# Pair 0 of a two-layer conditional matmul kernel as eight products, and rows of B loaded by four DMAs

## The chip, the cores and the metric

The kernel runs on one core of a Trainium2 chip. Its time is the device time in microseconds (us), the median over runs. A profiled execution has a span, from the first to the last instruction, and a time of its own. The engines are TensorE (PE; its weight loads are PEld), VectorE (DVE), ScalarE (ACT), GpSimd (POOL) and SyncE (SP), which issues nearly all transfers here. TensorE has a granted clock, shown as a share of full speed.

## The reference

```python
# x: (128, 128, 1024) f32: batch, channel, time
w = weights[conditions]                        # (128, 128, 128), one matrix per batch
x = x + einsum('bct,bcd->bdt', x, w)           # layer 0
H = einsum('btd,od->bto', x, W)                # layer 1, W is 1024 x 1024
xa = einsum('btd,brd->btr', x, A[adapter])     # rank 16, one of 8 adapters per batch
delta = einsum('btr,bor->bto', xa, Bm[adapter]) * scalings[adapter]
return x + H + delta
```

Both layers are linear and the second acts on the time axis, so the kernel applies W, with the identity added, first, adds the low-rank part, and multiplies by the layer-0 matrix (identity added) last. Every f32 operand is split into a high part, rounded to the fast f32 form that TensorE takes, and a low part; a product is three matmuls: high x high, high x low, low x high.

## The kernel before

The 128 batches form 64 pairs. The left matrix of a pair has two row blocks (the two batches, 128 rows each) and two column halves of 512 time steps; the right one is W cut into four quarters B11, B12, B21, B22 of 512 x 512. Strassen's method in Winograd's form needs seven products of such blocks: `product(0)` to `product(6)` in the PE block's `step`, each of four 128-deep slices with three matmuls, 84 matmuls of 128x512 per pair. Four of the left operands are sums of x blocks, made on GpSimd (`left_sums`, L629 to L640), and four of the right operands are sums of quarters, made once on VectorE (`right_sum`, L505: T1, T2, T3, N4). `w_high` on ScalarE (L380) and `w_low` on VectorE (L500) split each right operand, `x_high` (L391) and `x_low` (L509) each left one.

Beside the products a pair has an xa product (L275, 32 small matmuls), four low-rank products (`low_rank`, L281) with the rows of B in `b_sel`, and four finals of three matmuls (L289 to L291) with the layer-0 matrix. The results of the products stay in PSUM banks `a_ps` (two, by pair parity), `b_ps` and `c_ps`; `take_m1`, `take_m5`, `take_u2` copy three of them to SBUF, `z_sum` adds, `z_high` and `z_low` split, `out_copy` writes the final result to SBUF, and SP stores it.

Every engine has its own order of work, written by hand, with semaphores between them; pairs 0 and 1 are written out, a loop runs over the rest, two pairs at a time. TensorE takes product 0 with the final Z12 of the pair before in its middle, xa, product 1 with final Z21, products 2 and 3, the low-rank products into `c_ps` (`b_sel[0]`) and `a_ps` (`b_sel[1]`), product 4, product 5 with final Z11, a low-rank into `b_ps` (`lr12_done`), one into `a_ps`, and product 6 with final Z22. Each engine makes the operands of pair p+1 in between.

At the start SP loads B11, the 1 MB of x for pair 0, the indices, B12, the rows of A, B22, B (`b_raw`), the scalings, B21 and the layer-0 matrices. Product s of pair 0 waits for the right operand s, a whole 128x2048 tile (`w_lo_ready`, s + 1). GpSimd scales B and splits it and its difference of halves in three turns (L666 to L677), and SP writes the six parts to DRAM (`b_scratch`, L201); from there each pair's two adapters are read, each row block four times over (four groups of 32 partitions), by one DMA per `b_sel` of 512 KB with the broadcast of four as its outermost dimension:

```python
rows.rearrange("a v r o -> a (v r) o").to_broadcast([4, 2 * R, O])
```

In a step SP loads `b_sel[0]` for the next pair after `lr12_done`, then waits for the Z11 copy and stores it, then waits for product 6 and loads `b_sel[1]`. After that it reads the next indices, stores Z22, loads x of pair p+2 and the rows of A, stores Z12 and Z21, and loads the layer-0 matrices.

Of the kernel before, what the change touches and what calls it, by code (L numbers as in the profile page):

```python
# [8 lines left out]
ALU = mybir.AluOpType  # L9

P = 128
HALF = 512
# [4 lines left out]
def bass_cond_then_lora(nc: bass.Bass, x_t, cond, adapter, cond_w, w_t, a_t, b_t, scalings, out):  # L17

# [21 lines left out]
    with ExitStack() as ctx:  # L40
# [32 lines left out]
        x_raw = (x_raw0[:, :, :], arena[:, 0:2 * K * C].rearrange("p (b t) -> p b t", b=2))  # L73
        out_sb = [arena[:, 2048 + 512 * c:2048 + 512 * (c + 1)] for c in range(4)]
        b_raw = arena[:, 0:1024]

        B12, B11, B22, B21 = (arena[:, 1024 + 2048 * q:1024 + 2048 * (q + 1)] for q in range(4))
        T1 = T2 = B11
        T3 = B12
        N4 = B21  # L80
        RIGHT = (B11, T1, T2, B21, T3, B22, N4)

# [4 lines left out]

        a_ps = [psum(f"a_ps{s}") for s in range(2)]
        b_ps = psum("b_ps")
        c_ps = psum("c_ps")  # L90
# [5 lines left out]
        idx_loaded = sem("idx_loaded")  # L96
        x_loaded = [sem(f"x_loaded{s}") for s in range(2)]
# [3 lines left out]
        w_loaded = [sem(f"w_loaded{q}") for q in range(4)]  # L101
# [11 lines left out]
        b_scaled = sem("b_scaled")  # L113
# [5 lines left out]
        x_lo_ready = sem("x_lo_ready")  # L119
        prod_done = sem("prod_done")  # L120
# [4 lines left out]
        lr12_done = sem("lr12_done")  # L125
        m1_ready = sem("m1_ready")
# [16 lines left out]
        def _(sp):  # L143
# [21 lines left out]
            def load_b(adapters, j):  # L165
                rows = b_scratch[bass.ds(adapters[j], 1), :, :, j * HALF:j * HALF + O]
# [12 lines left out]
            def load_w(q, dst, k0, o0):  # L179
                sp.dma_start(dst.rearrange("p (k o) -> p k o", k=KH),  # L180
                             w_t[k0 * P:(k0 + KH) * P, o0:o0 + HALF].rearrange("(k p) o -> p k o", p=P)
                             ).then_inc(w_loaded[q], 16)

            load_w(0, B11, 0, 0)
            load_x(0, 0)
            sp.dma_start(adapter_sb[:, :], adapter).then_inc(idx_loaded, 16)
            sp.dma_start(cond_sb[:, :], cond).then_inc(idx_loaded, 16)
            load_w(1, B12, 0, HALF)
# [3 lines left out]
            load_w(2, B22, KH, HALF)  # L192
            sp.dma_start(b_raw, b_t).then_inc(b_loaded, 16)
            sp.dma_start(scal[:, :], scalings).then_inc(scal_loaded, 16)
            load_w(3, B21, KH, 0)
            load_wc(conds)

            for c in range(3):
                for v, ready in enumerate((b_hi_ready, b_lo_ready)):
                    sp.wait_ge(ready, c + 1)  # L200
                    sp.dma_start(b_scratch[:, v, :, c * HALF:(c + 1) * HALF],  # L201
                                 z_parts[c % 2][:, v, :].bitcast(F32)).then_inc(b_saved, 16)
# [4 lines left out]
            sp.wait_ge(w_lo_ready, 5)  # L207
            load_x(1, 1)

            def step(p, slot, first=False, loads_x=True, loads=True):  # L210
                if loads:
                    conds, adapters = picks(p + 1)
                row = held(2 * p)
                if not first:
                    before, before1 = held(2 * p - 2), held(2 * p - 1)
                    sp.wait_ge(out_act_ready, 2 * p)
                    store(before1, Z22)
                if loads_x:
                    sp.wait_ge(x_lo_ready, 7 * p + 7)
# [6 lines left out]
                if not first:  # L226
                    sp.wait_ge(out_dve_ready, 2 * p)
                    store(before, Z12)
                    store(before1, Z21)
# [11 lines left out]
            step(0, 0, first=True)  # L241
            step(1, 1)
            with sp.Fori(1, NP // 2 - 1) as i:
                step(2 * i, 0)
                step(2 * i + 1, 1)
            step(NP - 2, 0, loads_x=False)
            step(NP - 1, 1, loads_x=False, loads=False)
# [11 lines left out]
        def _(pe):  # L259
# [9 lines left out]
            def xa_product(p, slot, nth):  # L269
                pe.wait_ge(x_loaded[slot], 16 * (nth + 1))  # L270
# [22 lines left out]
            def step(p, slot, nth, first=False, second=False):  # L293
                def product(s, mid=None):
                    pe.wait_ge(x_lo_ready, 7 * p + s + 1)
                    if first:
                        pe.wait_ge(w_lo_ready, s + 1)
                    for k in range(KH):
                        mm = product_step(s, slot, k)
# [4 lines left out]

                def final_z12():
                    if not first:
                        pe.wait_ge(out_act_ready, 2 * p - 1)
                        final(p - 1, Z12)

                def final_z21():  # L310
                    if not first:
                        pe.wait_ge(out_act_ready, 2 * p)
                        final(p - 1, Z21)

                def final_z11():
                    pe.wait_ge(wc_lo_ready, p + 1)
                    if not first:
                        pe.wait_ge(out_dve_ready, 2 * p - 1)
                    final(p, Z11)

                def final_z22():
                    if not first:
                        pe.wait_ge(out_dve_ready, 2 * p)
                    final(p, Z22)


                if not first and not second:
# [3 lines left out]
                if not first:  # L331
                    pe.wait_ge(xa_lo_ready, 2 * p)
                xa_product(p, slot, nth)

                if not first:
                    pe.wait_ge(z_sum_ready, 3 * p)
# [7 lines left out]
                pe.wait_ge(b_sel_loaded[0], 16 * (p + 1))  # L344
# [3 lines left out]
                pe.wait_ge(b_sel_loaded[1], 16 * (p + 1))  # L348
                low_rank(a_ps[slot], 1, 0)
# [7 lines left out]
                low_rank(a_ps[slot], 1, 1)  # L357
                product(6, final_z22)

            step(0, 0, 0, first=True)  # L360
            step(1, 1, 0, second=True)
            with pe.Fori(1, NP // 2) as i:
                step(2 * i, 0, i)
                step(2 * i + 1, 1, i)
# [7 lines left out]
        def _(act):  # L372
            def w_high(s):
                if s in (0, 5):
                    act.wait_ge(eye_added, 1 if s == 0 else 2)
                elif s == 3:
                    act.wait_ge(w_loaded[3], 16)
                else:
                    act.wait_ge(t_ready, {1: 1, 2: 2, 4: 3, 6: 4}[s])
                nc.scalar.copy(w_parts[s][:, 0, :, :].rearrange("p k o -> p (k o)"), RIGHT[s]  # L380
                               ).then_inc(w_hi_ready, 1)

            def x_high(s, p, slot, nth, fresh=False):

                if not fresh:
                    act.wait_ge(prod_done, 7 * p - 6 + s)
                if s in (0, 3, 6):
                    act.wait_ge(x_loaded[slot], 16 * (nth + 1))
                else:
                    act.wait_ge(sum_ready, 4 * p + {1: 1, 2: 2, 4: 3, 5: 4}[s])  # L390
                nc.scalar.copy(x_hi[s][:, :], left(s, slot)).then_inc(x_hi_ready, 1)  # L391

            def z_high(p, c, slot, fresh=False):
                if c == Z21:
                    act.wait_ge(prod_done, 7 * p + 7)
                else:
                    act.wait_ge(z_sum_ready, 3 * p + c + 1)
                if not fresh:
                    act.wait_ge(final_done, 4 * p + c - 1)
                else:  # L400
                    act.wait_ge(b_saved, 96)
                src = (m1, m5, u2, a_ps[slot])[c]
                nc.scalar.copy(z_parts[c % 2][:, 0, :], src[:, :]).then_inc(z_hi_ready, 1)  # L403

            def out_copy(p, c, fresh=False):
                act.wait_ge(final_done, 4 * p + c + 1)
                if not fresh:
                    act.wait_ge(stored[c], 16 * p)
                else:
                    act.wait_ge(w_lo_ready, 7)  # L410
                nc.scalar.copy(out_sb[c], out_ps[c % 2][:, :]).then_inc(out_act_ready, 1)

            def take_m1(p, slot):
                act.wait_ge(prod_done, 7 * p + 1)
                nc.scalar.copy(m1[:, :], a_ps[slot][:, :]).then_inc(m1_ready, 1)

            def take_m5(p):
                act.wait_ge(prod_done, 7 * p + 2)
                nc.scalar.copy(m5[:, :], b_ps[:, :]).then_inc(m5_ready, 1)  # L419

            def take_u2(p, slot):
                act.wait_ge(prod_done, 7 * p + 3)
                nc.scalar.copy(u2[:, :], a_ps[slot][:, :]).then_inc(u2_ready, 1)
# [11 lines left out]


            for s in range(3):
                w_high(s)
                x_high(s, 0, 0, 0, fresh=True)
            take_m1(0, 0)  # L440
            xa_high(0)
            w_high(3)
            x_high(3, 0, 0, 0, fresh=True)
            take_m5(0)
            w_high(4)
            x_high(4, 0, 0, 0, fresh=True)
            wc_high(0, first=True)
            take_u2(0, 0)
            w_high(5)
# [278 lines left out]
```

## Time and profile before

| | us |
|---|---|
| median of 3 runs | 1627.97 |
| lowest, highest | 1624.23, 1633.49 |
| profiled execution | 1634.84 |
| its span | 1633.0 |
| TensorE busy | 1556.8 (95%) |
| VectorE, ScalarE, GpSimd busy | 902.1, 627.8, 522.1 |
| mean granted clock of TensorE | 0.988 |

A busy share is an average over the span; what bounds a stretch is read from the waits in it. The chain that ended last is followed back from the end: at each step to what released an instruction, or to the one before it on its engine. The DMA share is the mean over the core's 16 DMA engines, so 0.25 can be four engines at work all the time.

### The profile page before, as it was taken

What the parts mean: (1) busy time and instruction counts of PE and PEld (TensorE: products, weight loads), DVE (VectorE), ACT (ScalarE), POOL (GpSimd) and SP (SyncE); (2) the same over time, 40 slices, a digit from 0 to 9 for tenths busy, and PEclk for the clock granted to TensorE, in tenths of its full rate; (3) what the DMA queues carried; (4) which work ended last, traced back from release to release, by engine and by line L of the source; (5) the groups of instructions that cost most, each with busy time, mean ns of one, the idle gap of its engine ahead of it and who ended that gap; (6) DMA issues with size and microseconds to landing.
All of it is one profiled execution on the core that took longest, in us unless ns stands there. A gap on an engine that the chain in (4) does not pass through costs nothing.

```text
span 1633.0 us, 28238 instructions
## 1 busy us (share of the span) xinstructions
PE 1556.8 (95%) x8448; PEld 1252.9 (77%) x8448; DVE 902.1 (55%) x1163; ACT 627.8 (38%) x1224; POOL 522.1 (32%) x470
## 2 busy tenths in 40 slices
PE   3689999999999999999999999999999999999999
PEld 2478777787877877887787787788788777787887
DVE  6546546456556555556555465555556555555553
ACT  3334334343344333343343343343333333333342
POOL 8323323233233233233233233233233233233230
PEclk9799999999999999999999999999999999999999
DMA  5454454454554544554554544544544544544542
GB/s 183 117 151 136 138 160 130 132 150 128 156 150 129 154 140 135 159 145 132 156 148 127 157 136 136 163 139 135 160 142 134 158 138 136 160 140 135 158 144 81
DMA packets 111264, 232.95 MB, mean 143 GB/s; under 512 B 10003, under 2 KB 42773, under 8 KB 111253
## 3 DMA queue, kind: packets, MB, share of 16 engines
q1 hardware_dynamic: 111252, 232.82, 49.3%
q8 instruction: 4, 0.07, 0.0%
q14 instruction: 8, 0.06, 0.0%
HBM read 164.10 MB, written 68.68 MB: 143 GB/s over the span
## 4 chain that ended last, share of the span: by engine, by line
PE 62%; DMA 35%; POOL 1%; issue 1%; SPq 1%; DVE 0%; ACT 0%; DVEq 0%; POOLq 0%
DMA b_sel<-b_scratch 34%; PE a_ps L264 30%; PE b_ps L264 15%; PE c_ps L264 4%; PE a_ps L281 3%; PE out_ps L289 2%; PE out_ps L291 2%; PE out_ps L290 2%; PE xa_ps L275 2%; PE b_ps L281 1%; DMA b_scratch<-z_parts 1%; DMA cond_sb<-cond_dram 0%; POOL z_parts L677 0%; DMA arena<-w_t_dram 0%; PE c_ps L281 0%
## 5 line engine op out<-in xcount | busy, mean ns | idle before, releaser
L264 PE MATMUL a_ps<-w_parts,x_hi 128*128 128x512 f32 x2048 | 637.9, 393 | 18.3 <-DVE x_lo L509 18.3
L264 PEld LDWEIGHTS a_ps<-w_parts,x_hi 128*128 128x128 f32 x2048 | 387.6, 189 | 97.7 <-DVE x_lo L509 19.0
L264 PE MATMUL a_ps<-w_parts,x_lo 128*128 128x512 f32 x1024 | 401.4, 392 | 0.0
L264 PE MATMUL b_ps<-w_parts,x_hi 128*128 128x512 f32 x1024 | 324.5, 398 | 3.5 <-DVE x_lo L509 3.5
L509 DVE TENSOR_TENSOR x_lo<-x_sum,x_hi 128x512 fp32r<-128x512 f32 x256 | 252.1, 985 | 131.2 <-ACT x_hi L391 131.2
L645 POOL TENSOR_TENSOR wc_raw<-wc_raw,ident 128x128 f32<-128x128 f32 x128 | 63.5, 515 | 594.5 <-DMA wc_raw<-cond_w_dram 594.5
L264 PEld LDWEIGHTS b_ps<-w_parts,x_hi 128*128 128x128 f32 x1024 | 188.0, 188 | 52.2 <-issue 12.5
L264 PEld LDWEIGHTS a_ps<-w_parts,x_lo 128*128 128x128 f32 x1024 | 194.4, 190 | 41.2
L403 ACT CAST z_parts<-m 128x512 fp32r<-128x512 f32 x128 | 79.5, 621 | 337.2 <-DVE m L523 337.2
L264 PE MATMUL b_ps<-w_parts,x_lo 128*128 128x512 f32 x512 | 199.9, 390 | 0.0
L650 POOL TENSOR_TENSOR wc_lo<-wc_raw,wc_hi 128x256 fp32r<-128x256 f32 x64 | 47.5, 742 | 418.9 <-ACT wc_hi L434 418.9
L523 DVE TENSOR_TENSOR m<-c_ps,m 128x512 f32<-128x512 f32 x64 | 44.3, 692 | 232.2 <-PE c_ps L281 232.2
L264 PE MATMUL c_ps<-w_parts,x_hi 128*128 128x512 f32 x512 | 158.8, 391 | 7.7 <-DVE x_lo L509 7.7
L391 ACT CAST x_hi<-x_sum 128x512 fp32r<-128x512 f32 x256 | 158.5, 620 | 0.0
L264 PEld LDWEIGHTS c_ps<-w_parts,x_hi 128*128 128x128 f32 x512 | 96.8, 189 | 28.3 <-DVE x_lo L509 8.2
L543 DVE COPY arena<-out_ps 128x512 f32<-128x512 f32 x128 | 87.6, 684 | 51.3 <-PE out_ps L291 51.3
L264 PEld LDWEIGHTS b_ps<-w_parts,x_lo 128*128 128x128 f32 x512 | 96.5, 188 | 20.8
L419 ACT COPY m<-b_ps 128x512 f32<-128x512 f32 x64 | 37.7, 589 | 191.9 <-PE b_ps L264 191.9
L530 DVE TENSOR_TENSOR z_parts<-m,z_parts 128x512 fp32r<-128x512 f32 x128 | 89.1, 696 | 27.5 <-ACT z_parts L403 27.2
L509 DVE TENSOR_TENSOR x_lo<-x_raw,x_hi 128x512 fp32r<-128x512 f32 x96 | 87.2, 908 | 30.6 <-ACT x_hi L391 29.6
L403 ACT CAST z_parts<-u 128x512 fp32r<-128x512 f32 x64 | 39.8, 622 | 164.2 <-DVE u L523 164.2
L509 DVE TENSOR_TENSOR x_lo<-arena,x_hi 128x512 fp32r<-128x512 f32 x96 | 83.9, 874 | 32.8 <-ACT x_hi L391 31.6
(55 smaller groups left out, 1953.2 us busy)
## 6 DMA issues: line engine op xcount, KB each, us to landing
b_sel<-b_scratch SPq DMA_DIRECT2D x128, 512.0 KB
out_dram<-arena SPq DMA_DIRECT2D x256, 256.0 KB, 10.1
x_raw<-x_t_dram SPq DMA_DIRECT2D x32, 1024.0 KB, 11.7
arena<-x_t_dram SPq DMA_DIRECT2D x32, 1024.0 KB, 12.0
a_sel<-a_t_dram SPq DMA_DIRECT2D x128, 128.0 KB, 8.3
wc_raw<-cond_w_dram SPq DMA_DIRECT2D x128, 64.0 KB, 5.8
arena<-w_t_dram SPq DMA_DIRECT2D x4, 1024.0 KB, 7.3
b_scratch<-z_parts SPq DMA_DIRECT2D x6, 256.0 KB
```

Of the source, the lines that this page charges most:

```text
L264: mm = nc.tensor.matmul(bank[:, :], lhs[s][:, t], w_parts[s][:, v, k, :], start=OPENS[s] and k == 0 and v == 0 and lhs is x_hi, stop=k == ...
L275: mm = nc.tensor.matmul(xa_ps[32 * g:32 * (g + 1), 0:C], a_sel[j][:, k, :], x_raw[slot][:, j, k * C:(k + 1) * C], start=kk == 0, stop=kk = ...
L281: return nc.tensor.matmul(bank[:, :], xa_t[j][:, :], b_sel[j][:, half * HALF:(half + 1) * HALF], start=False, stop=True, skip_group_check= ...
L391: nc.scalar.copy(x_hi[s][:, :], left(s, slot)).then_inc(x_hi_ready, 1)
L403: nc.scalar.copy(z_parts[c % 2][:, 0, :], src[:, :]).then_inc(z_hi_ready, 1)
L419: nc.scalar.copy(m5[:, :], b_ps[:, :]).then_inc(m5_ready, 1)
L509: nc.vector.tensor_tensor(x_lo[s][:, :], left(s, slot), x_hi[s][:, :].bitcast(F32), ALU.subtract).then_inc(x_lo_ready, 1)
L523: nc.vector.tensor_tensor(held[:, :], acc[:, :], held[:, :], ALU.add).then_inc(z_sum_ready, 1)
L530: nc.vector.tensor_tensor(z_parts[c % 2][:, 1, :], src[:, :], z_parts[c % 2][:, 0, :].bitcast(F32), ALU.subtract).then_inc(z_lo_ready, 1)
L543: nc.vector.tensor_copy(out_sb[c], out_ps[c % 2][:, :]).then_inc(out_dve_ready, 1)
L645: op = nc.gpsimd.tensor_tensor(wc_raw[:, j, :], wc_raw[:, j, :], ident[:, :], ALU.add)
L650: nc.gpsimd.tensor_tensor(wc_lo[:, :, :], wc_raw[:, :, :], wc_hi[:, :, :].bitcast(F32), ALU.subtract).then_inc(wc_lo_ready, 1)
```

## The change

Two things, in one diff.

- **Rows of B.** `load_b` issues four DMAs of 32 rows (2-dimensional, no broadcast) in place of one; the semaphore counts 64 a load. `b_sel[1]` is loaded right after `b_sel[0]`, when `lr12_done` and a new `lr1_done` (the last low-rank product of the pair) have come, ahead of the Z11 store.
- **Pair 0.** No sums of x are used for it: `first_pair` makes eight products of three raw blocks of W (B11, B21, B22) and one sum (T1 = B12 - B11), into `a_ps[0]`, `a_ps[1]`, `b_ps`, `c_ps` and a new bank `d_ps`, 96 matmuls. B11 is loaded in two halves by ScalarE's queue, x of pair 0 in four blocks of 256 KB by SP's, B21 in two halves; B22 and B12 (last) stay whole. The operands are split in pieces as they land: B11 in four, B21, B22 and T1 in two. The parts of B are made by ScalarE (`b_high`, which scales) and VectorE (`b_low`); GpSimd makes only the difference. The other sums (T2, N4, T3) are made and split later, for pair 1. Since the arena is laid out anew, x of pair 1 goes into `x_raw0` (after pair 0's split) and x of pair 2 into B22's place, after T3 (`t_ready`, 5). The loops run from pair 2 as before, with the two x slots exchanged.

The core of the diff:

```diff
-                sp.dma_start(b_sel[j][:, :].bitcast(F32),
-                             rows.rearrange("a v r o -> a (v r) o").to_broadcast([4, 2 * R, O])
-                             ).then_inc(b_sel_loaded[j], 16)
+                rows = b_scratch[bass.ds(adapters[j], 1), :, :, j * HALF:j * HALF + O].rearrange("a v r o -> (a v r) o")
+                for g in range(4):
+                    sp.dma_start(b_sel[j][32 * g:32 * (g + 1), :].bitcast(F32), rows).then_inc(b_sel_loaded[j], 16)
...
+            load_x0(0)
             sp.dma_start(adapter_sb[:, :], adapter).then_inc(idx_loaded, 16)
             sp.dma_start(cond_sb[:, :], cond).then_inc(idx_loaded, 16)
+            load_x0(1)
+            load_x0(2)
+            load_x0(3)
+            sp.dma_start(scal[:, :], scalings).then_inc(scal_loaded, 16)
+            load_w(B21[:, 0:1024], KH, 2, 0, b21_loaded[0])
             sp.wait_ge(idx_loaded, 32)
             conds, adapters = picks(0)
             load_a(adapters)
+            load_w(B21[:, 1024:2048], KH + 2, 2, 0, b21_loaded[1])
             sp.dma_start(b_raw, b_t).then_inc(b_loaded, 16)
+            load_w(B22, KH, KH, HALF, b22_loaded)
             load_wc(conds)
+            load_w(B12, 0, KH, HALF, b12_loaded)
+            sp.wait_ge(x0_lo_ready, 4)
+            sp.wait_ge(xa_done, 1)
+            load_x(1, 0)
...
                     sp.wait_ge(lr12_done, p + 1)
                     load_b(adapters, 0)
+                    sp.wait_ge(lr1_done, p + 1)
+                    load_b(adapters, 1)
                 sp.wait_ge(out_act_ready, 2 * p + 1)
                 store(row, Z11)
-                if loads:
-                    sp.wait_ge(prod_done, 7 * p + 7)
-                    load_b(adapters, 1)
...
+            def first_pair():
+                for k in range(KH):
+                    pe.wait_ge(w_lo_ready, k + 1)
...
+                    mm = first_product(a_ps[1], 0, 0, k, True)
...
+                    mm = first_product(a_ps[0], 1, 0, k, True)
...
+                xa_product(0, 0)
...
+                    first_product(c_ps, 2, 3, k, True)
...
+                    first_product(a_ps[0], 3, 3, k, False)
...
+                    mm = first_product(b_ps, 2, 5, k, True)
...
+                    mm = first_product(d_ps, 3, 5, k, True)
...
+                    mm = first_product(d_ps, 1, 1, k, False)
...
+                pe.wait_ge(b_sel_loaded[0], 64)
+                low_rank(c_ps, 0, 0).then_inc(lr11_done, 1)
+                pe.wait_ge(b_sel_loaded[1], 64)
+                low_rank(a_ps[0], 1, 0)
+                low_rank(a_ps[0], 1, 1)
+                low_rank(d_ps, 1, 0).then_inc(lr1_done, 1)
+                for k in range(KH):
+                    mm = first_product(b_ps, 0, 1, k, False)
...
+                low_rank(b_ps, 0, 1).then_inc(lr12_done, 1)
+                pe.wait_ge(wc_lo_ready, 1)
+                final(0, Z11)
+                final(0, Z22)
```

VectorE's order from B's parts to pair 1's operands is, after the change: `b_low(2)`, T1 in halves, its low part in halves, T2, `x_low` 0 and 1 of pair 1, the Z11 and Z22 sums and low parts of pair 0, the Z12 sum, `x_low(2)`, Z12's low part, the low part of T2, Z21's, `x_low(3)`, N4, an `out_copy`, `x_low(4)`, T3, `x_low` 5 and 6, `xa_low(1)`, an `out_copy`, the low parts of T3 and N4, then `x_low` 0 to 2 of pair 2 and the Z11 sum of pair 1.

## Rows read from the trace of the kernel before

**Rows 1.** The page: span, part 1 (busy us, share, instructions), part 4 (chain by engine).

```profile
span 1633.0 us, 28238 instructions
...
PE 1556.8 (95%) x8448; PEld 1252.9 (77%) x8448; DVE 902.1 (55%) x1163; ACT 627.8 (38%) x1224; POOL 522.1 (32%) x470
...
PE 62%; DMA 35%; POOL 1%; issue 1%; SPq 1%; DVE 0%; ACT 0%; DVEq 0%; POOLq 0%
```

**Rows 2.** Waits of TensorE after 140 us: total us, times, longest us.

```profile
PE a_ps L281 <- DMA b_sel<-b_scratch: 23.2, 36, 1.9
```

**Rows 3.** Timeline, xa products of pairs 2, 41, 43, 63: start us, duration us.

```profile
107.09 1.08 PE L275 MATMUL xa_ps<-x_raw,a_sel 128*32 128x128 f32 x32
...
1071.07 0.75 PE L275 MATMUL xa_ps<-arena,a_sel 128*32 128x128 f32 x20
...
1118.88 0.97 PE L275 MATMUL xa_ps<-arena,a_sel 128*32 128x128 f32 x28
...
1606.77 1.08 PE L275 MATMUL xa_ps<-arena,a_sel 128*32 128x128 f32 x32
```

**Rows 4.** Windows: us, busy of five engines, last PEclk, DMA share, GB/s.

```profile
28.00:35.00 7.00, 5.55 (x19) 3.82 (x17) 6.91 (x6) 4.69 (x6) 6.63 (x3) 0.81 0.45 135
56.00:60.00 4.00, 0.76 (x1) 0.29 (x1) 3.17 (x3) 0.62 (x1) 0.00 (x0) 0.50 0.26 104
2.60:5.10 2.50, 0.00 (x0) 0.00 (x0) 0.00 (x0) 0.00 (x0) 0.00 (x0) 1.00 1.01 387
1026.00:1030.00 4.00, 4.00 (x19) 3.34 (x18) 1.46 (x2) 1.41 (x3) 0.74 (x1) 1.00 0.97 234
```

**Rows 5.** Timeline of SP in a steady step.

```profile
1015.79 0.65 SPq L167 DMA_DIRECT2D b_sel<-b_scratch  x1
...
1019.43 0.60 SPq L167 DMA_DIRECT2D b_sel<-b_scratch  x1
```

**Rows 6.** Timeline of TensorE, the low-rank product after it; brackets: idle before.

```profile
1033.29 0.47 PE L281 MATMUL a_ps<-b_sel,xa_t 128*128 128x512 f32 x1 [0.35 <-DMA b_sel<-b_scratch]
```

**Rows 7.** Timeline from the start.

```profile
0.70 0.46 SPq L180 DMA_DIRECT2D arena<-w_t_dram  x1
...
6.05 1.69 POOL L619 TENSOR_TENSOR arena<-arena,ident 128x128 f32<-128x128 f32 x4 [4.61 <-DMA arena<-w_t_dram]
...
11.35 0.93 SPq L161 DMA_DIRECT2D a_sel<-a_t_dram  x2
...
16.99 1.22 PE L264 MATMUL a_ps<-w_parts,x_hi 128*128 128x512 f32 x2 [16.99 <-DVE x_lo L509]
...
57.44 2.28 DVE L500 TENSOR_TENSOR w_parts<-arena,w_parts 128x2048 fp32r<-128x2048 f32 x1
```

**Rows 8.** Waits of SP's queue after 140 us.

```profile
SPq L167 <- PE b_ps L281: 605.5, 60, 12.8
```

**Rows 9.** The chain that ended last, in order of time: start, us, what.

```profile
40.70 3.97 DMA b_scratch<-z_parts
45.71 15.07 DMA b_sel<-b_scratch
61.69 4.26 PE a_ps L264 x12
...
127.88 2.72 PE a_ps L264 x12
```

**Rows 10.** Groups by line, 0 to 110 us: busy us, mean ns, idle before.

```profile
L509 DVE TENSOR_TENSOR x_lo<-x_sum,x_hi 128x512 fp32r<-128x512 f32 x12 | 11.3, 952 | 2.1 <-ACT x_hi L391 2.1
...
L523 DVE TENSOR_TENSOR m<-c_ps,m 128x512 f32<-128x512 f32 x2 | 1.4, 692 | 17.9 <-PE c_ps L281 17.9
...
L391 ACT CAST x_hi<-x_sum 128x512 fp32r<-128x512 f32 x12 | 7.2, 618 | 0.0
...
L629 POOL TENSOR_TENSOR x_sum<-arena 128x512 f32<-128x512 f32 x2 | 3.0, 1513 | 19.7 <-DMA arena<-x_t_dram 19.7
```

More of the change, by code:

```diff
@@ L225, in step @@
                     load_a(adapters)
[L226 to L229, printed above, removed]
+                sp.wait_ge(out_dve_ready, 2 * p)
+                store(before, Z12)
+                store(before1, Z21)
                 if loads:
@@ L291, in final, with first_product @@
                 nc.tensor.matmul(o, wc_lo[:, j, :], zh, start=False, stop=True).then_inc(final_done, 1)
-            def step(p, slot, nth, first=False, second=False):
+            def first_product(bank, block, s, k, opens):
+                t = slice(k * C, (k + 1) * C)
+                for lhs, v in ((x_hi, 0), (x_hi, 1), (x_lo, 0)):
+                    mm = nc.tensor.matmul(bank[:, :], lhs[FIRST[block]][:, t], w_parts[s][:, v, k, :],
+                                          start=opens and k == 0 and v == 0 and lhs is x_hi, stop=False,
+                                          skip_group_check=True)
+                return mm
@@ L451, in _ @@
-            z_high(0, Z11, 0, fresh=True)
-            w_high(6)
-            x_high(6, 0, 0, 0, fresh=True)
-            z_high(0, Z22, 0, fresh=True)
-            z_high(0, Z12, 0)
-            out_copy(0, Z11, fresh=True)
-            for s in range(6):
-                x_high(s, 1, 1, 0)
-            def step(p, slot, nth, next_nth, second=False, last=False):
-                z_high(p - 1, Z21, 1 - slot)
-                out_copy(p - 1, Z22, fresh=second)
+            for h in range(2):
+                act.dma_start(B11[:, 1024 * h:1024 * (h + 1)].rearrange("p (k o) -> p k o", k=2),
+                              w_t[2 * h * P:2 * (h + 1) * P, 0:HALF].rearrange("(k p) o -> p k o", p=P)
+                              ).then_inc(b11_loaded[h], 16)
@@ new lines, in _ @@
+            nc.scalar.copy(u2[:, :], a_ps[1][:, :]).then_inc(u2_ready, 1)
+            for h in range(2):
+                act.wait_ge(t_ready, h + 1)
+                w_high(1, slice(1024 * h, 1024 * (h + 1)))
+            wc_high(0, first=True)
+            x_high(0, 1, 0, 0, second=True)
+            x_high(1, 1, 0, 0, second=True)
+            act.wait_ge(t_ready, 3)
+            w_high(2)
+            z_high(0, Z11, None, first=True)
+            z_high(0, Z22, None, first=True)
+            act.wait_ge(b_saved, 96)
@@ new lines, in _ @@
+            x_high(2, 1, 0, 0, second=True)
+            act.wait_ge(first_done, 3)
+            x_high(3, 1, 0, 0, second=True)
+            z_high(0, Z12, None, first=True)
+            out_copy(0, Z11, first=True)
+            z_high(0, Z21, a_ps[0], first=True)
+            out_copy(0, Z22, first=True)
+            act.wait_ge(first_done, 6)
+            x_high(4, 1, 0, 0, second=True)
+            x_high(5, 1, 0, 0, second=True)
+            x_high(6, 1, 0, 0, second=True)
+            take_m1(1, a_ps[1])
@@ L463, in step @@
+            x_high(5, 2, 1, 0)
+            def step(p, slot, nth, next_nth, last=False):
+                bank = a_ps[1 - slot]
+                z_high(p - 1, Z21, a_ps[slot])
+                out_copy(p - 1, Z22)
                 x_high(6, p, slot, nth)
-                take_m1(p, slot)
+                take_m1(p, bank)
                 if not last:
@@ L564, in _ @@
-            z_sum(0, Z11, 0)
-            w_low(5)
-            right_sum(N4, B21, T2)
-            x_low(5, 0, 0)
-            z_low(0, Z11, 0)
-            z_sum(0, Z22, 0)
-            dve.wait_ge(t_ready, 4)
-            w_low(6)
-            x_low(6, 0, 0)
-            z_low(0, Z22, 0)
-            z_sum(0, Z12, 0)
-            z_low(0, Z12, 0)
-            for s in range(5):
-                x_low(s, 1, 1)
-            def step(p, slot, second=False, last=False):
+            x0_low(0)
+            w_low(0, 1, slice(0, 512))
@@ new lines, in _ @@
+            for h in range(2):
+                w_low(1, 9 + h, slice(1024 * h, 1024 * (h + 1)))
+            dve.wait_ge(t_ready, 2)
+            dve.wait_ge(w_lo_ready, 10)
+            right_sum(T2, B22, T1)
+            x_low(0, 1, 0)
+            x_low(1, 1, 0)
+            z_sum(0, Z11, None, first=True)
+            z_low(0, Z11, None)
+            z_sum(0, Z22, d_ps, first=True)
+            z_low(0, Z22, None)
+            z_sum(0, Z12, None, first=True)
+            x_low(2, 1, 0)
+            z_low(0, Z12, None)
@@ L580, in step @@
+            z_sum(1, Z11, a_ps[1])
+            z_low(1, Z11, a_ps[1])
+            z_sum(1, Z22, a_ps[1])
+            x_low(3, 2, 1)
+            z_low(1, Z22, a_ps[1])
+            z_sum(1, Z12, a_ps[1])
+            x_low(4, 2, 1)
+            z_low(1, Z12, a_ps[1])
+            def step(p, slot, last=False):
+                bank = a_ps[1 - slot]
                 x_low(5, p, slot)
-                z_low(p - 1, Z21, 1 - slot)
+                z_low(p - 1, Z21, a_ps[slot])
                 x_low(6, p, slot)
-                out_copy(p - 1, Z12, fresh=second)
+                out_copy(p - 1, Z12)
```

493 lines of the change are left out of this document (296 added, 197 removed).

## The prediction, made before the changed kernel ran

> **What bounds the kernel now.** I read the page first. The span is 1633.0 us, the profiled execution 1634.84 us, so 1.84 us lie around the span. TensorE is busy for 95% of it, yet 35% of the chain that ended last is DMA [rows 1]. So TensorE is the bound, with one transfer that ends just behind it. The table of waits names it: after 140 us TensorE waited 36 times, 23.2 us in all, for `b_sel`, and for hardly anything else [rows 2].
>
> Then the starts of the xa product, one per pair, as a ruler. From pair 2 (107.09) to pair 63 (1606.77) there are 61 steps in 1499.68 us, 24.59 us each. Two steps from 1071.07 to 1118.88 took 47.81, 23.91 each [rows 3]: a step in which TensorE waits for nothing. The surplus is 0.68 us a step, 41 us over 61. It is more than the 23.2 us of waiting, because a wait also makes the next matmul longer and a long one lowers the clock (the chain has twelve matmuls in 2.72 us, or in 4.26 us after a stall [rows 9]).
>
> Why `b_sel` is late. Its second load was issued at 1019.43 and its low-rank product ran at 1033.29 after 0.35 us of waiting [rows 5, 6], 13.9 us for 512 KB. While only `b_sel` moved, the 16 DMA engines were 0.26 busy at 104 GB/s [rows 4]: four engines, as many as the broadcast has copies. So each load needs 5.0 us, the two follow one another, and then the 1 MB of x joins (share 0.97, but 234 GB/s where W alone moved at 387 [rows 4]).
>
> The rest lies at the start. The first matmul ran at 16.99 [rows 7], pair 0's low-rank product stood until 60.8 for the first `b_sel` [rows 9], and pair 2's ruler is at 107.09, where a kernel without stalls would be at about two steps.
>
> **Part 1, rows of B by four DMAs.** Removed: two issues a step; added: eight. An issue of `b_sel` takes 0.6 us, with its registers 0.65 [rows 5], so the queue works 6 x 0.65 = 3.9 us more per step. SP waited 605.5 us in 60 steps for the product after which `b_sel` is loaded [rows 8], 10.1 us a step: this hides the issues. What is queued behind them (the store of Z11, pair p+1's indices, the store of Z22, the load of x) goes out about 1 us later or not at all, and x has a whole step of reserve. `b_sel[1]` is moved ahead: it follows `b_sel[0]` at once and no longer waits for product 6 and the Z11 store. So the eight issues run from 1015.8 to 1021.0. The product that needs them would stand at 1032.9. That leaves 12 us for the last 128 KB.
>
> No row shows a transfer of 32 rows. Bounds: at W's 387 GB/s [rows 4] 128 KB last 0.34 us, so the last lands some 2.5 us after its issue, at 1023.5. If each still ran on four engines at 104 GB/s, the megabyte takes 10.1 us from about 1017.5, so 1027.6, and up to 1030 if x comes in between. Both are ahead of 1032.9, so the wait goes in both. I take the first. What is late next? In the wait-free steps nothing else held TensorE, so 23.91 is its own work. I take 23.92: 61 x (24.585 - 23.92) = 40.6 us saved. Bounds: 0 to 41.8; nothing below zero here unless SP becomes the bound (a rival).
>
> The trace has the broadcast at 0.26 and the write of `b_scratch`, whose outermost size is 8, at 0.45 of 16 engines [rows 4]. The Trainium skill (DMA: Bandwidth & Descriptors, "Why a DMA increments its semaphore by 16 and not by 1") says that the engine count is the largest number up to 16 that divides the slowest dimension of both sides; by it 32 rows use all 16, the upper of my two speeds. No run here shows that yet, and the sum is the same by either.
>
> **Part 2, the start.** Worked out along the path of the first pairs.
>
> *Landing.* The first MB of W was issued at 0.70 and used at 6.05 [rows 7]; 1 MB at 387 GB/s is 2.7 us, so 2.65 are latency. Now B11 (two halves, from ACT's queue) and x of pair 0 (four blocks, SP's) share the engines: after 1 MB, 6.0, the first half of B11 and two x blocks are there; after 2 MB, 8.7, the rest. *First matmul:* 128x128 identity 0.42 (four took 1.69 [rows 7]), ACT 128x512 0.62, VectorE 0.69 to 0.95 [rows 10]: 8.0 instead of 16.99, since only 512 columns of W need be split. The three later pieces come 1 us apart (the third waits for the second half); ACT and VectorE keep ahead of matmuls at the slow clock.
>
> *Pair 0* has eight products, 96 matmuls instead of 84: 12 x 0.227 = 2.7 us more TensorE work, no sums of x for it. First 24 matmuls: some nine at 0.43, the rest at 0.23, 8.0 to 15.1. xa product 1.08: 16.2. s3, 24 matmuls: 21.7. s5, 24: 27.1; its pieces (B21, B22) land by 16.2, and VectorE ends them at 22.6. s1 on `d_ps`: T1 waits for B12, last in the queue (19.2), but VectorE reaches it at 23.4 only, after B's low parts; two halves of T1 (1.15 each, half of the 2.28 of a whole piece [rows 7]), two of the low part: 28.2; first s1 product ends at 29.9.
>
> *The B round trip then decides.* The high and low parts of B are now made by ACT and VectorE between 17.9 and 23.4 (POOL had its last part ready at 40.7 [rows 9]). Their six writes queue behind the 1 MB of x for pair 1, which SP issues at 16.3 and which ends, behind B12, at 20.9. Writes ran at 135 GB/s [rows 4], 1.95 us for 256 KB; six: 32.6. The last was 3.97 us from issue to landing [rows 9]; with about 1 us to land, 33.6 to 34.3. Eight `b_sel` issues of 0.65: 39.5; landed 40.3 (now 60.8). Bounds: 30 if writes follow their issues (23.4 + 3.97, then 2.6 of issues), 44 if they serialize at 3.97.
>
> *To the end of pair 0.* TensorE stood from 29.9 to 38, so its clock is the lower one, as in the stall before (granted 0.50 at 56 to 60, the 1.2 GHz level, with TensorE idle ahead of it [rows 4]). Three low-rank products, twelve matmuls, one low-rank, two finals: 4 us slow, the rest fast: 47.3.
>
> *Pair 1* would be 23.9, but VectorE holds a row of work from lr12 (45.9): three steps of 0.7 [rows 10], the low part of T2 2.3, two 0.7, N4 2.3, a copy and x_low 1.4, T3 2.3: 57.7. Only then is x of pair 2 loaded into B22's place (5.35 as W [rows 7]): 63.1; two sums on POOL at 1.5 [rows 10], x_high, x_low, the Z11 sum and its parts (3.9): 70 to 71, before final Z11, half a product, and product 6. It ends near 76.4, 5 us later than without stall. The xa product stands 3.4 us into a step (twelve matmuls and a final): pair 2's ruler at 79.8 instead of 107.1, 27.3 us saved. Bounds: 70 (B early, no stall in pair 1) and 92 (writes serialized, VectorE slowed by POOL to 1.5 of its time, as x at 0.95 was beside 0.69 for a sum of the same size from PSUM [rows 10]).
>
> **Sum.** 79.8 + 61 x 23.92 (1459.1) + 26.2 (from pair 63's xa product to the end, 1633.0 - 1606.8, unchanged) = 1565.1 us of span; with 1.84 around it 1567. The profiled execution is 6.9 us above the median of the runs (1627.97). I take nothing off for that: the new time is built from steps without wait, and the waits are what I take the runs to differ in.
>
> **Rivals.** *The steps don't gain (12%).* If `b_sel` still ends last, as when 32-row reads of the same rows collide (packets of x and `b_sel` together moved at 234 GB/s), the 40.6 us stay: 1607. For it: the same bytes. Against: 12 us of reserve.
>
> *The start doesn't gain (13%).* A matmul at 8 is worth little if the B round trip, pair 1's stalls and the low clock eat it: ruler at 107, 1594. For it: most of the old start was such waits. Against: the writes begin 7 us sooner and end a chain of POOL steps.
>
> *Slower (4%): small transfers in a row.* If the four transfers of a load don't overlap but each pays issue to landing like a lone write, 3.97 us [rows 9], eight take 31.8 us from 1015.8, where 17.1 are there. From 17.1 / 8 = 2.1 us each a step grows; from (17.1 + 0.7) / 8 = 2.2 it is slower than now; at 3.97 a step is 14.7 us over 23.9, about 2480 us in all. Against: SP has no wait between the four, and two a_sel issues took 0.93 together [rows 7], so that they overlap; writes of twice the size came every 1.95 us in a row. The Trainium skill (DMA: Bandwidth & Descriptors, "Rules for kernel authors") advises one transfer of 128 partitions over two halves and coalescing small ones, with about 2.0 us fixed each ("Anatomy of one DMA"); paid in a row, an estimate from that page is eight times 2.3, 18.4 us, a step 1.3 us over the floor and 1648 in all.
>
> **Chances.** Both gains 68%, 1567 with its own range 1553 to 1583. Faster by over 0.5%, which is about what can be told from no change here: 68 + 12 + 13 = 93%; same 3% (what is left: both parts at the poor ends of their bounds); slower 4%. Range 1553 to 1599: low end from the ruler at 70 and steps of 23.90, high end from the ruler at 92 and 0.3 us left per step (18 us), which takes in the second rival.
>
> **What would show it.** The wait for `b_sel` after the start gone, the ruler at 23.9 throughout; the DMA share over 0.8 while `b_sel` moves; first matmul near 8; pair 0's low-rank at 38 to 40, pair 2's ruler near 80. It is wrong if another wait of TensorE stands in the steps, or if pair 0's low-rank comes after 50.

## The result and the profile after

The changed kernel takes 1565.89 us (median of 4 runs, 1563.99 to 1566.85); the ratio to the kernel before, which took 1630.73 us beside it, is 0.9598, with an interval of 0.9550 to 0.9646. The profiled execution took 1566.41 us with a span of 1564.6. The forecast was 1567.

The page after, parts 1 and 4, and from its part 6 the new loads (count, KB each, us from issue to landing), against [rows 1]:

```profile
span 1564.6 us, 28879 instructions
...
PE 1540.6 (98%) x8461; PEld 1254.2 (80%) x8461; DVE 869.5 (56%) x1170; ACT 629.1 (40%) x1230; POOL 469.1 (30%) x459
...
PE 95%; issue 2%; POOL 1%; DMA 1%; SPq 0%; DVE 0%; ACT 0%; POOLq 0%; ACTq 0%
...
b_sel<-b_scratch SPq DMA_DIRECT2D x512, 128.0 KB, 2.7
```

DMA had 35% of the chain that ended last; now it has 1%, and TensorE 95%. What TensorE waited for after 110 us, in the answer to [rows 2], is one final at the very end:

```profile
PE out_ps L326 <- DVE z_parts L706: 0.8, 1, 0.8
```

The ruler, xa products of pairs 1, 2, 3 and 63 (start us, duration), against [rows 3]:

```profile
48.05 1.08 PE L312 MATMUL xa_ps<-x_raw,a_sel 128*32 128x128 f32 x32
...
80.41 1.08 PE L312 MATMUL xa_ps<-arena,a_sel 128*32 128x128 f32 x32
...
104.31 1.08 PE L312 MATMUL xa_ps<-x_raw,a_sel 128*32 128x128 f32 x32
...
1538.31 1.08 PE L312 MATMUL xa_ps<-x_raw,a_sel 128*32 128x128 f32 x32
```

From pair 2 on there are 61 steps in 1457.90 us, 23.90 each, as the 23.90 between pairs 2 and 3. So 41.8 us came from the steps and 26.7 from the start (107.09 to 80.41). Pair 1 is not a clean step: 48.05 to 80.41 is 32.4 us.

Windows, against [rows 4] (us, busy of five engines, last PEclk, DMA share, GB/s): the writes of `b_scratch`, the first `b_sel`, a steady `b_sel`, and two stretches with a lowered clock:

```profile
24.00:27.00 3.00, 3.00 (x15) 2.47 (x14) 3.00 (x4) 1.07 (x2) 0.13 (x1) 1.00 0.52 203
...
33.00:36.00 3.00, 0.71 (x1) 0.23 (x1) 2.40 (x3) 2.42 (x2) 2.92 (x3) 0.86 0.93 246
...
1007.00:1010.00 3.00, 3.00 (x15) 2.49 (x14) 2.36 (x3) 1.72 (x5) 1.77 (x2) 1.00 0.99 261
...
69.00:72.50 3.50, 3.15 (x8) 2.50 (x9) 2.10 (x4) 1.14 (x2) 1.25 (x3) 0.54 0.15 37
37.00:42.00 5.00, 4.83 (x11) 3.80 (x12) 2.44 (x3) 1.85 (x4) 1.61 (x3) 0.50 0.29 80
```

`b_sel` now holds 0.99 of the 16 engines where the broadcast held 0.26 [rows 4]. Its eight transfers are through at about 1012, 5 us after the first byte, and the product that needs the last of them runs at 1022.7, some 11 us later. The writes still hold half of the engines.

The timeline of the first two pairs (start, duration, what, idle before), against [rows 7, 9]:

```profile
7.76 1.22 PE L333 MATMUL a_ps<-w_parts,x_hi 128*128 128x512 f32 x2 [7.76 <-DVE w_parts L659]
...
30.90 3.67 SPq L189 DMA_DIRECT2D b_sel<-b_scratch  x8
...
35.11 0.71 PE L318 MATMUL c_ps<-b_sel,xa_t 128*128 128x512 f32 x1 [3.84 <-DMA b_sel<-b_scratch]
...
37.17 1.22 PE L318 MATMUL a_ps<-b_sel,xa_t 128*128 128x512 f32 x2 [1.35 <-DMA b_sel<-b_scratch]
...
44.56 0.62 PE L302 MATMUL a_ps<-w_parts,x_hi 128*128 128x512 f32 x2
...
54.71 0.42 SPq L166 DMA_DIRECT2D arena<-x_t_dram  x1
...
59.61 3.31 POOL L832 TENSOR_TENSOR x_sum<-arena 128x512 f32<-128x512 f32 x1 [17.62 <-DMA arena<-x_t_dram]
...
60.78 0.50 PE L318 MATMUL a_ps<-b_sel,xa_t 128*128 128x512 f32 x1 [2.36 <-ACT u L528]
...
69.35 0.76 PE L326 MATMUL out_ps<-z_parts,wc_hi 128*128 128x512 f32 x1 [3.96 <-DVE z_parts L706]
```

Pair 0 ends at 44.56. In pair 1 TensorE stands 2.4 us for the copy u2 and 4.0 for final Z11, and after the second the granted clock is 0.54 on average over 3.5 us, mostly the 1.2 GHz level, after TensorE stood idle.

### The profile page after: what moved, and what is told of

It is laid out like the page before. It is cut to its first block, busy times and chain, and to the rows that moved or that the text cites. A ratio compares the mean times of both kernels' runs of the same rounds, so it can differ in the third digit from the quotient of the medians.

```text
span 1564.6 us, 28879 instructions
## 1 busy us (share of the span) xinstructions
PE 1540.6 (98%) x8461; PEld 1254.2 (80%) x8461; DVE 869.5 (56%) x1170; ACT 629.1 (40%) x1230; POOL 469.1 (30%) x459
## 4 chain that ended last, share of the span: by engine, by line
PE 95%; issue 2%; POOL 1%; DMA 1%; SPq 0%; DVE 0%; ACT 0%; POOLq 0%; ACTq 0%
PE a_ps L302 43%; PE b_ps L302 23%; PE c_ps L302 11%; PE xa_ps L312 4%; PE out_ps L326 4%; PE out_ps L328 4%; PE out_ps L327 4%; PE a_ps L318 2%; PE b_ps L318 1%; PE c_ps L318 1%; DMA arena<-w_t_dram 1%; POOL x_sum L832 0%; DMA cond_sb<-cond_dram 0%; POOL wc_raw L848 0%; POOL x_sum L836 0%
## 5 line engine op out<-in xcount | busy, mean ns | idle before, releaser
L302 PE MATMUL a_ps<-w_parts,x_hi 128*128 128x512 f32 x2016 | 620.6, 389 | 0.0
L302 PEld LDWEIGHTS a_ps<-w_parts,x_hi 128*128 128x128 f32 x2016 | 378.4, 188 | 78.5
L302 PE MATMUL a_ps<-w_parts,x_lo 128*128 128x512 f32 x1008 | 392.1, 389 | 0.0
L302 PE MATMUL b_ps<-w_parts,x_hi 128*128 128x512 f32 x1008 | 319.1, 398 | 0.0
L682 DVE TENSOR_TENSOR x_lo<-x_sum,x_hi 128x512 fp32r<-128x512 f32 x252 | 224.1, 889 | 129.6 <-ACT x_hi L494 129.5
L302 PEld LDWEIGHTS a_ps<-w_parts,x_lo 128*128 128x128 f32 x1008 | 189.2, 188 | 39.3
L848 POOL TENSOR_TENSOR wc_raw<-wc_raw,ident 128x128 f32<-128x128 f32 x128 | 58.3, 477 | 214.8 <-DMA wc_raw<-cond_w_dram 214.8
L706 DVE TENSOR_TENSOR z_parts<-u,z_parts 128x512 fp32r<-128x512 f32 x64 | 102.9, 1608 | 15.9 <-ACT z_parts L508 15.7
L682 DVE TENSOR_TENSOR x_lo<-x_raw,x_hi 128x512 fp32r<-128x512 f32 x96 | 78.1, 813 | 57.5 <-ACT x_hi L494 57.5
L326 PE MATMUL out_ps<-z_parts,wc_hi 128*128 128x512 f32 x256 | 100.0, 391 | 4.8 <-DVE z_parts L706 4.8
```

Source lines behind the costliest of these rows:

```text
L302: mm = nc.tensor.matmul(bank[:, :], lhs[s][:, t], w_parts[s][:, v, k, :], start=OPENS[s] and k == 0 and v == 0 and lhs is x_hi, stop=k == ...
L326: nc.tensor.matmul(o, wc_hi[:, j, :], zh, start=True, stop=False)
L682: nc.vector.tensor_tensor(x_lo[s][:, :], left(s, slot), x_hi[s][:, :].bitcast(F32), ALU.subtract).then_inc(x_lo_ready, 1)
L706: nc.vector.tensor_tensor(z_parts[c % 2][:, 1, :], src[:, :], z_parts[c % 2][:, 0, :].bitcast(F32), ALU.subtract).then_inc(z_lo_ready, 1)
L848: op = nc.gpsimd.tensor_tensor(wc_raw[:, j, :], wc_raw[:, j, :], ident[:, :], ALU.add)
```

## The experiments

The runs below were made in three groups, in which the kernel before had medians of 1627, 1638 and 1634 us. Only the third (GpSimd's low part first, both moves, and the last version) has the changed kernel beside it, at 1567.09 us; elsewhere small differences are read from the rulers of the profiled executions.

The rulers have a spread too. In six executions with the same pair 0 (the changed kernel twice, four DMAs at the old place, and the three runs that change the order of pair 1 alone) pair 1's xa product stood at 47.97 to 50.09. So a difference of less than 2 us in the start, between two executions, shows nothing by itself. The length of pair 1 is steadier: 32.3 and 32.4 us in the two executions of the changed kernel.

### One broadcast DMA at the new place

```diff
-                for g in range(4):
-                    sp.dma_start(b_sel[j][32 * g:32 * (g + 1), :].bitcast(F32), rows).then_inc(b_sel_loaded[j], 16)
+                sp.dma_start(b_sel[j][:, :].bitcast(F32),
+                             rows.rearrange("a v r o -> a (v r) o").to_broadcast([4, 2 * R, O])
+                             ).then_inc(b_sel_loaded[j], 16)
```

> The changed kernel with load_b as one broadcast DMA again, but at its new place right after lr12. Theory A (the late end of the broadcast came from two things, four engines and a late issue; either cure alone clears the steps): in the steps the two loads run on four engines at 104 GB/s, 10.1 us from about 1.8 us after the issue, so they land 12 to 14.5 us after lr12, ahead of the 17.1 us after which the product needs them: steps stay at 23.9. At the start the first b_sel takes 5 us instead of about 2 to land and the second 10, so pair 0 ends 5 to 7 us later: 1570 to 1573 us. Theory B (the sixteen engines are what clears it): the waits for b_sel come back, steps of 24.2 to 24.6, 1590 to 1612 us.

Measured: 1584.08 us (1582.20 to 1586.36). The ruler and TensorE's wait after 110 us:

```profile
89.74 1.08 PE L313 MATMUL xa_ps<-arena,a_sel 128*32 128x128 f32 x32
...
1556.93 1.08 PE L313 MATMUL xa_ps<-x_raw,a_sel 128*32 128x128 f32 x32
```

```profile
PE a_ps L319 <- DMA b_sel<-b_scratch: 3.4, 8, 1.1
```

The steps take 1467.19 / 61 = 24.05 us. So the earlier issue alone took away 32.5 of the 41.8 us; 9.3 stayed, more than A allowed and far less than B. The other 9.3 us are the start's: 89.74 instead of 80.41. A's claim that either cure alone clears the steps is wrong for this one.

The table counts 3.4 of the 9.3 us as waiting. The clock has no part in the rest, as it stayed at full speed over the steps:

```profile
110.00:1580.00 1470.00, 1465.41 (x8060) 1189.66 (x8058) 849.95 (x1096) 582.48 (x1155) 447.38 (x419) 1.00 0.50 145
```

By the starts of the matmuls, 8.7 of the 9.3 us stand at the product that waits for `b_sel[1]` and the matmul behind it, and in the kernel before 37.4 of the 41.8 us stand at the same place. So the late `b_sel` is nearly the whole surplus, and the table of waits counts too little of it. One of the eight late loads, in the chain that ended last (issue, us to landing):

```profile
997.37 16.57 DMA b_sel<-b_scratch
```

### Four DMAs at the old place

```diff
                     load_b(adapters, 0)
-                    sp.wait_ge(lr1_done, p + 1)
-                    load_b(adapters, 1)
                 sp.wait_ge(out_act_ready, 2 * p + 1)
                 store(row, Z11)
+                if loads:
+                    sp.wait_ge(prod_done, 7 * p)
+                    load_b(adapters, 1)
```

> The changed kernel with four DMAs of 32 rows, but b_sel[1] loaded at its old place in the steps, after the Z11 store and product 6. Theory A (the broadcast was late by two things, four engines and a late issue; sixteen engines alone clear the steps): eight issues take 3.6 us in the changed kernel, so four 1.8; the second load goes out 3.6 us after lr12 and lands some 4.5 us later, 9 us ahead of its product; steps of 23.9, 1566 us, no difference that can be measured. Theory C (the place counts as much as the engines; with one broadcast at the new place a fifth of the surplus was left): the load meets the x of the next pair as before, waits of 0.2 to 0.6 us a step, 1578 to 1605 us.

Measured: 1568.01 us (1564.42 to 1568.22). The ruler of pairs 2 and 63:

```profile
82.07 1.08 PE L313 MATMUL xa_ps<-arena,a_sel 128*32 128x128 f32 x32
...
1539.97 1.08 PE L313 MATMUL xa_ps<-x_raw,a_sel 128*32 128x128 f32 x32
```

1457.90 us again, 23.90 a step. The sixteen engines alone clear the steps; the place is worth nothing beside them.

### Two DMAs of 64 rows

```diff
+                for g in range(2):
+                    sp.dma_start(b_sel[j][64 * g:64 * (g + 1), :].bitcast(F32),
+                                 rows.rearrange("a v r o -> a (v r) o").to_broadcast([2, 2 * R, O])
+                                 ).then_inc(b_sel_loaded[j], 16)
```

> The changed kernel with each load as two DMAs of 64 rows, each a broadcast of two over 32 rows. If the engines that a DMA uses are as many as its outermost size (2 here), 1 MB a step passes through two engines, 52 GB/s: 20.2 us, plus about 2 us until the first byte and 2.5 us of other transfers on the same two engines, against 17.1 us: 5 to 8 us of waiting in each step, 1880 to 2080 us in all. If it is the number of DMAs or the size of each that freed the changed kernel, two DMAs of 256 KB lie between one and four: 1566 to 1600 us.

Measured: 2342.30 us, one run. While only `b_sel` moved (window), and the wait after 110 us:

```profile
1008.00:1012.00 4.00, 4.00 (x46) 3.30 (x46) 1.95 (x4) 1.56 (x4) 0.00 (x0) 1.00 0.14 55
```

```profile
PE a_ps L320 <- DMA b_sel<-b_scratch: 593.3, 62, 11.2
```

0.14 of sixteen engines are two, at 55 GB/s: the engines of a load are its outermost size, not the number of DMAs. Two DMAs are far worse than one. The price was put too low: 9.6 us of waiting in a step instead of 5 to 8. That is some 100 of the 262 us by which the whole lies over the range (1.6 x 62); the rest goes with the clock, which falls after these long waits (mean 0.851 over the span, against 0.993 with one broadcast).

### Part 1 alone

The kernel before with `load_b` as four DMAs and `b_sel[1]` right after `b_sel[0]` (`lr1_done` added); all else as before.

> The kernel before with part 1 alone: four DMAs of 32 rows per load and b_sel[1] right after b_sel[0]; pair 0 as before. By the prediction's split (steps 40.6 us, start 27.3 us) the whole of 27.3 us would be missing: 1594 us. The rival split, after the run with one broadcast at the new place, whose start was 9.3 us later than the changed kernel's: the transfer of b_sel is part of the start too. The first b_sel takes 15 us in pair 0 and another 16 us in pair 1 before; with four DMAs some 4.5 us each, so pair 2's xa product comes 8 to 20 us earlier than at 107 and the whole takes 1575 to 1586 us, and pair 0's eight products are worth 10 to 20 us, not 27.

Measured: 1579.91 us (1579.43 to 1580.92). Ruler of pairs 1, 2 and 63:

```profile
69.56 1.08 PE L274 MATMUL xa_ps<-arena,a_sel 128*32 128x128 f32 x32
...
93.45 1.08 PE L274 MATMUL xa_ps<-x_raw,a_sel 128*32 128x128 f32 x32
...
1551.35 1.08 PE L274 MATMUL xa_ps<-arena,a_sel 128*32 128x128 f32 x32
```

Steps of 23.90 from pair 1 on. Part 1 brings 13.6 us at the start as well (107.09 to 93.45), part 2 the other 13.0 (93.45 to 80.41); the spread of some 2 us holds for both. Part 2 puts pair 1's xa product 21.5 us earlier (69.56 to 48.05) and gives 8.5 back in pair 1, 32.4 against 23.9.

### B's copy written by sixteen engines

```diff
-        b_scratch = nc.dram_tensor("b_scratch", (NA, 2, R, 3 * HALF), F32).ap()
+        b_scratch = nc.dram_tensor("b_scratch", (NA, R, 2, 3 * HALF), F32).ap()
...
-                sp.dma_start(b_scratch[:, 0, :, c * HALF:(c + 1) * HALF], hi.bitcast(F32)).then_inc(b_saved, 16)
+                sp.dma_start(b_scratch[:, :, 0, c * HALF:(c + 1) * HALF].rearrange("a r o -> (a r) o"), hi.bitcast(F32)).then_inc(b_saved, 16)
...
-        "a_t": np.concatenate([a_t, a_t], axis=3),
+        "a_t": np.repeat(a_t, 2, axis=3),
```

The low parts' write and the rows that `load_b` reads are changed in the same way.

> The changed kernel with the DRAM copy of B laid out (adapter, rank, part, column), so that each of the six writes is 128 rows outermost; the columns of A are repeated in that order on the way in. Theory W (the six writes on eight of sixteen engines, 22 to 30 us in the trace, set when pair 0 goes on): each write takes 0.7 us instead of 1.3, the last lands at 27.3 (its issue at 24.7 and some 2.5 us) instead of 30.9, TensorE's wait for b_sel at 35 shrinks from 3.8 us to 0 or 1 and pair 0 ends 3 to 5 us earlier, also for the clock: 1561 to 1563 us. Rival (pair 0's end is held by VectorE's row of work or by the eight issues of b_sel instead): 1565 to 1566 us.

Measured: 1564.24 us (1562.89 to 1564.85). Window of the writes; SP's `b_sel` issues after the last write has landed; ruler of pairs 1 and 2:

```profile
24.00:27.00 3.00, 3.00 (x15) 2.47 (x14) 3.00 (x4) 0.93 (x1) 0.35 (x1) 1.00 1.00 384
```

```profile
29.33 3.66 SPq L189 DMA_DIRECT2D b_sel<-b_scratch  x8
...
46.48 1.08 PE L312 MATMUL xa_ps<-x_raw,a_sel 128*32 128x128 f32 x32
...
78.82 1.08 PE L312 MATMUL xa_ps<-arena,a_sel 128*32 128x128 f32 x32
```

The share went from 0.52 to 1.00, and the last landing came 1.6 us earlier (30.90 to 29.33). It arrives at pair 1 (48.05 to 46.48) and pair 2 (80.41 to 78.82), and 46.48 is ahead of all six executions with the narrow writes; TensorE's wait for the first `b_sel` is 2.1 us instead of 3.8. So the B round trip does set pair 0's end, as Theory W says, though the gain is known only to some 2 us. The size was missed. The last write goes out at 24.93 in this run, so with full speed it was bound by its issue, and it took 4.4 us to land, not 2.5.

### Pair 1's order on ACT and VectorE

ACT copies u2 ahead of `x_high(0)` of pair 2. VectorE does all of its Z11 work and the sum of Z22 ahead of its work on x of pair 2, and the low part of Z22 behind one piece of it; on ACT the high parts of Z11 and Z22 still stand behind `x_high(0)` and `x_high(1)`.

> The changed kernel with another order of pair 1's work on ACT and VectorE: the copy u2 ahead of x_high(0) of pair 2, and the sums and parts of Z11 and Z22 ahead of x_low(0) to x_low(2) of pair 2; the same instructions. Theory P (pair 1's 32.4 us instead of 23.9 are waits of TensorE behind work that waits for x of pair 2, which lands at 59.6 us: 2.4 us for u2, 4.0 for final Z11, and the lower clock after it): pair 1 falls to 25 to 27 us, the whole to 1558.5 to 1561 us. Rival (the low parts of T3 and N4 and VectorE's own load set it, whatever the order): pair 1 stays over 30 us, 1564 to 1566 us.

Measured: 1567.17 us (1566.24 to 1568.20), pair 1 at 32.0 us (50.09 to 82.10). No gain, and the wait of final Z11 has a new releaser:

```profile
PE out_ps L326 <- POOL wc_lo L853: 4.4, 1, 4.4
```

GpSimd makes the low part of pair 1's layer-0 matrix behind its sums for pair 2. Neither what Theory P expected nor its rival: a third queue took over.

### GpSimd's low part first, alone

```diff
-            left_sums(2, 1, 0)
             wc_low(1)
+            left_sums(2, 1, 0)
             wc_eye(2)
```

> The changed kernel itself once more, beside the three others of this group, as their common foot: 1564 to 1568 us, pair 1 at 32.4 us from xa product to xa product.

> The changed kernel with one thing moved: GpSimd makes the low part of pair 1's layer-0 matrices ahead of the sums for pair 2, which wait for x of pair 2. In the run with the other order on ACT and VectorE the wait of final Z11 had passed to this low part (4.4 us). Theory Q (three in-order queues each hold something that final Z11 or u2 needs behind x of pair 2, and the last to end decides, so one alone gains nothing): pair 1 stays at 32 us, no difference from the changed kernel. Rival (GpSimd's was the one that decided in the changed kernel too): pair 1 at 27 us or less, 5 us faster.

Measured: 1566.23 us against 1567.09 for the changed kernel beside it, with ranges that overlap (1566.16 to 1567.42, 1566.20 to 1568.12). Pair 1 is 31.0 us in it, against 32.3 in the changed kernel. As Theory Q has it, one queue alone gains nothing that can be told in the time.

### Both moves

> The changed kernel with both moves: the order on ACT and VectorE, and GpSimd's low part first. Theory Q: the wait goes now, with the lower clock after it: pair 1 at 25 to 27 us, 1558 to 1562 us. Rival (VectorE's own load beside GpSimd, 3.15 us for a low part of W that takes 2.28 alone, takes the place): pair 1 at 29 us or more, 1563 us or more.

Measured: 1563.96 us (1562.98 to 1564.60), 3.1 below the changed kernel. Pair 1 (48.26 to 76.99) is 28.7 us, between the two theories; the time is in the rival's range. What TensorE did is as Theory Q has it: final Z11 waits no more, and the granted clock does not fall in pair 1 (1.00 from 43 to 77 us). But final Z12 of pair 1, which stands in the middle of pair 2's first product, now waits 2.8 us (first row Z11, second Z12):

```profile
64.53 0.39 PE L326 MATMUL out_ps<-z_parts,wc_hi 128*128 128x512 f32 x1
...
74.70 0.50 PE L326 MATMUL out_ps<-z_parts,wc_hi 128*128 128x512 f32 x1 [2.76 <-DVE z_parts L706]
```

The low part of Z12 stands on VectorE behind two low parts of x of pair 2, which took 1.6 and 1.75 us with GpSimd at work beside them (70.8 to 74.0). The slow low part of W that the rival names did not come: both took 2.3 us. So the waits of Z11 were behind x of pair 2 in three queues, and with these gone Z12, behind x of pair 2 on VectorE, is next.

### Sixteen engines for the writes, T3 earlier, the new order; without and with GpSimd's move

The order is not quite that of the run above: ACT makes the high part of Z11 ahead of `x_high(0)`, and VectorE makes T3 and its low part ahead of `x_low(5)`.

> The changed kernel with B's DRAM copy written by sixteen engines (worth 1.6 us at pair 2 in its own run), pair 1's order as in the run beside it, and T3 with its low part earlier on VectorE. If the terms add: pair 1 at 24 to 25.5 us, pair 2's xa product at 70 to 72 instead of 80.4, 1555 to 1558 us. If one hides the other (pair 0's end 1.6 us earlier only lengthens pair 1): 1557 to 1560 us.

Measured without it: 1562.94 us (1562.33 to 1563.04), final Z11 standing 4.8 us for GpSimd's low part again, so outside both ranges.

> B written by sixteen engines, T3 earlier, pair 1's other order on all three engines. If the terms add: pair 2's xa product near 69 instead of 80.4, 1553 to 1557 us, 9 to 12 us less than the changed kernel beside it. If something else takes the place: 1558 to 1563 us.

Measured with it: 1557.97 us (1557.55 to 1558.49), 9.1 below the changed kernel beside it (0.994 of it). The ruler of pairs 1 and 2:

```profile
45.30 1.08 PE L312 MATMUL xa_ps<-x_raw,a_sel 128*32 128x128 f32 x32
...
71.58 1.08 PE L312 MATMUL xa_ps<-arena,a_sel 128*32 128x128 f32 x32
```

Pair 1 is 26.3 us and pair 2's ruler stands at 71.6. This version beats both kernels. It ends 1 us above the range for terms that add and at the edge of the other, with 2.4 us over a clean step left in pair 1. What each of its parts gives was not separated.

## Why the prediction came out, and which of its steps did not

**The sum.** Its three terms: ruler of pair 2 at 79.8 (80.41 measured), steps of 23.92 (23.90), rest 26.2 (26.3). The last two are read straight off steps that already stood in the trace of before; that a step without wait shows TensorE's own work was right, since no other wait came up in 61 of them.

**The cause of the late `b_sel`** was right, four engines and a late issue, and the experiment at the old place shows that the engines are the one that matters. *The bound beside it failed*: "if each still ran on four engines ... the wait goes in both". With the broadcast at the new place 9.3 us stayed in the steps. The landing was put at 1027.6 to 1030, 11.8 to 14.2 us after the first issue; in the eight steps of the table the second load landed 17.2 to 18.1 us after it. Only x was taken to come in between, for 2.4 us. Two stores go out there as well, 2 and 6 us after the loads, and x 8 us after; which of them cost how much is not shown. The sum did not rest on this step.

*The size of the surplus* was explained by longer matmuls and a lowered clock on top of 23.2 us of waiting. In the trace of before the clock fell after 140 us only twice, to half speed for 3.4 us each, which costs some 3.4 us. More of the difference is the lateness of `b_sel` that the table doesn't count, in the 37.4 us at its product.

**The engine count.** The rule in the Trainium skill (DMA: Bandwidth & Descriptors, "Why a DMA increments its semaphore by 16 and not by 1") holds here on all four sizes: 0.14 of the engines for two copies, 0.26 for four, 0.52 for eight, 0.99 for 32 rows. The advice of the same page of the Trainium skill to make one transfer of many (its "Rules for kernel authors"), which stood behind the slower rival, did not bear on this case: eight issues took 3.67 us, and the transfers overlap. The fixed 2.0 us in that rival's estimate are given by the Trainium skill (DMA: Bandwidth & Descriptors, "Anatomy of one DMA") for transfers issued by GpSimd; here SP issues them.

**The start** agrees at its two ends and not in the middle, and two misses of opposite sign made the end look better than its parts:

- First matmul 7.76 (8.0 said), xa product of pair 0 at 15.12 (15.1 said): right.
- *The speed of the writes was mis-sized.* 1.95 us a write came from a stretch of [rows 4] at 135 GB/s, in which they held 0.45 of the engines and partly waited to be issued; back to back they ran at 203 GB/s (0.52), 1.29 us. The last landed at 30.9 instead of 33.6 to 34.3, though x ahead of them ended at about 23 rather than 20.9.
- *The issue of `b_sel` was mis-sized*: 0.65 us from the broadcast, 3.67 / 8 = 0.46 with 32 rows. The first low-rank product came at 35.1 (38 said), pair 0 ended at 44.6 (47.3 said): 2.7 us too late in the forecast.
- *Pair 1 was mis-sized the other way*: 5 us of stall said, 8.5 measured. The issue of x (10.2 us after pair 0's end; 10.4 said) and its landing (4.9; 5.35) were right. But the first sum on GpSimd took 3.31 us, not 1.5, the low parts of x on VectorE beside it 1.5 to 1.8 us, and the clock that falls after TensorE stands was priced in pair 0 and forgotten in pair 1: 3.5 us at 0.54 of it, 1.6 us.

**The split between the parts failed.** The 27.3 us at the start stood under part 2. Part 1 alone gives 13.6 of the 26.7, as the loads of `b_sel` hold pairs 0 and 1 too: the prediction's own line on 60.8 for the first `b_sel` said so, and the sum of part 1 left it out.

**The range** is a little wider than its terms: they give 1556 (ruler at 70) and some 1597 (ruler at 92), where 1553 and 1599 are said.

**The rivals.** "The steps don't gain" is out by the ruler; "the start doesn't gain" names something real, 8.5 of 21.5 us given back in pair 1, but not all of it; "small transfers in a row" is out, as a load of 128 KB lands 2.7 us after its issue and the eight are issued without a stop.

## What to carry to other kernels

Ask of every DMA how many of the engines it holds: a share of 0.26 at 104 GB/s while nothing else moves is a shape to be changed, and a broadcast outermost is one. Where a step that stands for nothing exists in the trace, its length forecasts the kernel without the wait well, here to 0.02 us a step. And when a wait at a start is taken away, look in every in-order queue for what stands behind the same late transfer: moving it in one or two of three gained nothing that could be told, in all three 3 us.

## What had not been expected of the hardware

The eight loads of `b_sel` on sixteen engines run at 246 to 261 GB/s with the engines 0.93 to 0.99 busy, where W ran at 387 [rows 4] and x, a few us later in the same step, at 399 (1016 to 1018, share 1.01). The four loads read the same 32 rows, and whether that is the cause was not tried. With the broadcast gone the other transfers got shorter too: x of 1 MB lands in 5.4 us instead of 11.7, a store in 3.1 instead of 10.1, by the two pages.
